# Sums of sampled half tiles: from GpSimd and whole calls to pieces on VectorE

## The edit

GpSimd only gathers and stores. One `Samples` object with one set of buffers serves all stages; half tiles are numbered 0 to 31 across the batches. Beside the attentions each half's sums are cut into 24 pieces of two heads or less (10 for the scores, 14 behind the softmax), which VectorE runs one by one in given steps of the attention's heads; where a step drains banks of the coming head, the pieces stand ahead of the drains. The cross attention of batch 1 is written out head by head instead of as a loop. Beside it lie the sums of halves 0 to 7 and the gathers of 0 to 9; beside the mixture the sums of 8 to 12 and the gathers of 10 to 13; the self attention's first part has the sums of 13 and 14 and gathers 14 and 15. Half 15 is scored at the start of the positions and put out at the start of the self attention's second part, which has 16 to 18 in pieces. From half 19 on the order is as before.

```diff
+    def piece(self, dve, n, k):
+        j, u = divmod(n, 2)
...
+        if k == 0:
+            dve.wait_ge(self.qw_in[u], 32 * j + 32)
+            dve.wait_ge(self.gathered[u], 16 * self.SS * j + 16 * self.SS)
+        steps.settle()
+        if k < 8:
+            h = 2 * (k // 2)
+            r = slice(h, h + 2)
+            prod = self.prod[:, h % 4:h % 4 + 2, :, :]
+            if k % 2 == 0:
+                q = self.qp[u][:, :].rearrange("p (h d) -> p h d", h=HS)
+                steps.did(dve.tensor_tensor(prod, kv[:, r, :, 0, :], q[:, r, :].unsqueeze(2).to_broadcast([P, 2, 2 * NK5, HD]),
+                                            ALU.mult))
+            else:
+                steps.did(dve.tensor_reduce(s10[:, r, :, :].rearrange("p h k m -> p h (k m)"), prod, X, ALU.add))
...
+        else:
+            h, part = 2 * ((k - 12) // 3), (k - 12) % 3
+            prod = self.prod[:, h % 4:h % 4 + 2, :, :]
+            if part == 0:
...
+                steps.did(dve.tensor_tensor(prod, kv[:, r, :, 1, :], a, ALU.mult))
+            else:
...
+                steps.did(dve.tensor_reduce(self.target(n)[:, h * HD:(h + 1) * HD],
+                                            prod[:, part - 1, :, :].rearrange("p s d -> p d s"), X, ALU.add))
+            if k == self.PIECES - 1:
+                steps.settle()
+                dve.sem_inc(self.o_done[u], 1)
...
             def step(j, u, s, left):
-                if smp and s == S_SCORES and half_at(j, u):
-                    smp.scores(dve, *half_at(j, u))
-                if smp and s == S_OUT and half_at(j, u):
-                    smp.output(dve, *half_at(j, u))
+                row = s < NK and (1, NA) in units[s]
+                mine = sums.get((j * HU + u, s), ()) if sums else ()
+                if not row:
+                    for n, k in mine:
+                        smp.piece(dve, n, k)
                 if s < NK:
                     for ahead, a in units[s]:
                         if left is None or ahead <= left:
                             unit(j, u + ahead, a)
+                if row:
+                    for n, k in mine:
+                        smp.piece(dve, n, k)
...
         @block.gpsimd
         def _(pool):
-            if late:
-                late.gather_halves(pool, late_halves)
-            elif smp:
-                smp.gather(pool)
+            if beside:
+                beside(pool)
...
+        SELF = (0, 1, 1, 2)
+        cross_sums = spread(1, (1, 2, 3, 5, 6, 7, 8, 9, 10, 11, 12, 13, 13, 13, 14), range(8))
+        own_a_sums = spread(1, SELF, (13, 14))
+        own_b_sums = spread(4, (0, 1, 1, 2, 2, 3), (16, 17))
+        last_sums = spread(13, (0, 1, 1, 2, 2, 3), (18,), Samples.SCORED)
+        cross(1, smp=smp, first=0, sums=cross_sums[0], weigh=cross_sums[1], beside=lambda pool: fetches(pool, 0, 10))
+        mixture(1, smp=smp, early=8, scores_at={"start": 8, "k1": 9, "e0_1": 10, "e2_1": 11, "e5_0": 12},
+                output_at={"v1": 9, "e1_1": 10, "e3_1": 11, "e6_0": 12}, beside=lambda pool: fetches(pool, 10, 14))
+        own(1, "1a", part=0, smp=smp, sums=own_a_sums[0], weigh=own_a_sums[1], beside=lambda pool: fetches(pool, 14, 16))
+        positions(1, part=0, smp=smp, scores=(15,))
...
+        own(1, "1b", part=1, smp=smp, first=16, behind=15, sums=sums, weigh=weigh, beside=lambda pool: fetches(pool, 16, 20))
+        positions(1, part=1, smp=smp, done=(19,), beside=lambda pool: fetches(pool, 20, 21))
```

More of the change, by code:

```diff
@@ L481, with __init__ @@
     SS = NS // 2
-    def __init__(self, t, table, qp_dram, idx_dram, wt_dram, out, first, tiles, sums_on_pool=False, into=None):
+    PER = 2 * S // P
+    PIECES, SCORED = 24, 10
+    def __init__(self, t, tables, qp_dram, idx_dram, wt_dram, out):
         HS, SS = self.HS, self.SS
-        self.sums_on_pool, self.into = sums_on_pool, into
-        self.pool_steps, self.sums_done, self.a_done = t.sem("pool_steps"), t.sem("sums_done"), t.sem("a_done")
-        self.table, self.drams, self.first, self.tiles = table, (qp_dram, idx_dram, wt_dram, out), first, tiles
+        self.into = None
+        self.tables, self.drams = tables, (qp_dram, idx_dram, wt_dram, out)
         self.rows = [t.sb(f"rows{i}", [P, SS, 2 * PAIR]) for i in range(2)]
@@ L494, in __init__ @@
         self.s5, self.red = t.sb("s5", [P, HS, NK5]), t.sb("sred", [P, HS, 1])
-        self.o = None if into else [t.sb(f"so{i}", [P, HS * HD]) for i in range(2)]
+        self.o = [t.sb(f"so{i}", [P, HS * HD]) for i in range(2)]
         self.idx_in, self.qw_in, self.gathered = t.sems("idx_in", 2), t.sems("qw_in", 2), t.sems("gathered", 2)
         self.steps_sem, self.s_done, self.e_done = t.sem("sample_steps"), t.sem("s_done"), t.sem("e_done")
-        self.o_done, self.o_free, self.stored = t.sems("so_done", 2), t.sems("so_free", 2), t.sems("so_stored", 2)
+        self.o_done, self.stored = t.sems("so_done", 2), t.sems("so_stored", 2)
@@ L499, in __init__ @@
         self.passed = t.sem("samples_passed")
[L501 to L552, removed]
@@ L554, in gather_halves, with target, fetch @@
-    def gather_halves(self, pool, halves):
-        for n in halves:
-            j, u = divmod(n, 2)
+        self.steps = Steps(None, self.steps_sem, 0)
+        self.steps.begin(0)
+    def target(self, n):
+        j, u = divmod(n, 2)
+        return self.into(j, u) if n >= self.PER else self.o[u][:, :]
+    def fetch(self, pool, n, part):
+        j, u = divmod(n, 2)
+        if part == 0:
             pool.wait_ge(self.idx_in[u], 16 * j + 16)
@@ L561, in gather_halves, with store, load_first, load_idx @@
             pool.sem_inc(self.passed, 1)
[L562 to L571, removed]
+        table = self.tables[n // self.PER].rearrange("(n a) -> n a", a=1)
+        for s in range(part * self.SS // 2, (part + 1) * self.SS // 2):
+            pool.indirect_dma_start(self.rows[u][:, s, :], None, table,
+                                    bass.IndirectOffsetOnAxis(self.idx[u][:, s:s + 1], 0)).then_inc(self.gathered[u], 16)
+    def store(self, pool, n):
+        j, u = divmod(n, 2)
+        W = self.HS * HD
+        pool.wait_ge(self.o_done[u], j + 1)
+        pool.sem_inc(self.passed, 1)
+        pool.dma_start(self.drams[3][j * P:(j + 1) * P, u * W:(u + 1) * W], self.o[u][:, :]).then_inc(self.stored[u], 16)
+    def load_first(self, act, n):
+        self.load_idx(act, n)
+        self.load_idx(act, n + 1)
+        self.load_qw(act, n)
+    def load_idx(self, eng, n):
+        j, u = divmod(n, 2)
         SS = self.SS
-        eng.dma_start(self.idx[u][:, :], self.drams[1][bass.ds((j + self.first) * P, P), u * SS:(u + 1) * SS]).then_inc(self.idx_in[u], 16)
-    def load_qw(self, eng, j, u):
+        eng.dma_start(self.idx[u][:, :], self.drams[1][j * P:(j + 1) * P, u * SS:(u + 1) * SS]).then_inc(self.idx_in[u], 16)
+    def load_qw(self, eng, n):
+        j, u = divmod(n, 2)
         qp_dram, _, wt_dram, _ = self.drams
         SS, W = self.SS, self.HS * HD
-        r = bass.ds((j + self.first) * P, P)
+        r = slice(j * P, (j + 1) * P)
         eng.dma_start(self.wt[u][:, :, :].rearrange("p s a -> p (s a)"), wt_dram[r, 2 * u * SS:2 * (u + 1) * SS]).then_inc(self.qw_in[u], 16)
@@ L585, in views @@
         return kv, self.wt[u][:, :, :].rearrange("p (h k) m -> p h k m", h=self.HS)
[L587 to L628, removed]
@@ L630, in scores @@
-    def scores(self, dve, j, u):
+    def piece(self, dve, n, k):
+        j, u = divmod(n, 2)
         HS, s5, red, s10 = self.HS, self.s5[:, :, :], self.red[:, :, :], self.s10
         kv, w = self.views(u)
-        self.steps = Steps(dve, self.steps_sem, 8 if self.sums_on_pool else 16)
-        self.steps.begin(2 * j + u)
+        steps = self.steps
+        steps.eng = dve
+        if k == 0:
[12 more added lines that the diff above has]
+                steps.did(dve.tensor_reduce(s10[:, r, :, :].rearrange("p h k m -> p h (k m)"), prod, X, ALU.add))
+        elif k == 8:
+            steps.did(dve.tensor_tensor(s10[:, :, :, :], s10[:, :, :, :], w, ALU.mult))
+            steps.settle()
+            steps.did(dve.tensor_tensor(s5, s10[:, :, :, 0], s10[:, :, :, 1], ALU.add))
+        elif k == 9:
+            steps.did(dve.tensor_reduce(red, s5, X, ALU.max))
+            steps.settle()
+            steps.did(dve.tensor_tensor(s5, s5, red.to_broadcast([P, HS, NK5]), ALU.subtract))
+            steps.settle()
+            dve.sem_inc(self.s_done, 1)
+        elif k == 10:
+            dve.wait_ge(self.e_done, n + 1)
+            steps.did(dve.tensor_reduce(red, s5, X, ALU.add))
+            steps.settle()
+            steps.did(dve.reciprocal(red, red))
+        elif k == 11:
+            steps.did(dve.tensor_tensor(s5, s5, red.to_broadcast([P, HS, NK5]), ALU.mult))
+            steps.settle()
+            steps.did(dve.tensor_tensor(self.a10[:, :, :, :], w, s5.unsqueeze(3).to_broadcast([P, HS, NK5, 2]), ALU.mult))
+        else:
+            h, part = 2 * ((k - 12) // 3), (k - 12) % 3
```

(212 more changed lines are left out.)

28 lines of the change are left out of this document (5 added, 23 removed).

## The program it belongs to

```python
off = einsum(Qp, Woff) + boff                  # 5 offsets for each query and head
loc_x = mod(ref + off + loc, sign_lens)
x0 = floor(ix); dx = ix - x0; i0 = x0; i1 = i0 + 1
sk = 0.5 * (w0 * gather(Kh, i0) + w1 * gather(Kh, i1))
sv = 0.5 * (w0 * gather(Vh, i0) + w1 * gather(Vh, i1))
scores = einsum('bhqd,bhqkd->bhqk', Qh / sqrt(HD), sk)
ctx = einsum('bhqk,bhqkd->bhqd', softmax(scores), sv)
```

## The kernel as it stood

| what | value |
|---|---|
| median of 3 runs | 4121.45 us (4117.11 to 4122.94) |
| profiled execution, its own time | 4121.71 us |
| its span in the profile | 4119.8 us |
| TensorE (PE) busy | 3502.0 us, 85% |
| VectorE (DVE) busy | 2159.8 us, 52% |
| ScalarE (ACT) busy | 1341.6 us, 33% |
| GpSimd (POOL) busy | 1608.4 us, 39% |

### One profiled run, no edit

One profiled execution on the slowest core, in us unless ns is written; L12 is line 12 of the kernel. 1 busy time (PEld: TensorE's weight loads), 2 busy tenths in 40 slices (PEclk: granted clock), 3 DMA queues, 4 the chain that ended last, 5 costly groups with the idle time before them and its releaser, 6 DMA issues. The chain is left out here.

```text
span 4119.8 us, 40923 instructions
## 1 busy us (share of the span) xinstructions
PE 3502.0 (85%) x13568; PEld 1864.3 (45%) x13568; DVE 2159.8 (52%) x3640; ACT 1341.6 (33%) x1686; POOL 1608.4 (39%) x1602
## 2 busy tenths in 40 slices
PE   8999799999899899759999989994948746886976
PEld 6777333333578433333333337771323223333444
DVE  4432566655433455456555536764646754554553
ACT  2110155555310255305444442002523412341332
POOL 1111000000000000037887857775717747777750
PEclk9999799999899899869999999996977867998987
DMA  5554422220331222243323325324425436222210
GB/s 192 159 169 124 87 47 45 38 41 19 121 113 41 67 52 61 97 108 73 83 66 87 68 74 175 119 89 96 104 82 117 107 104 171 73 53 85 53 55 13
DMA packets 373948, 363.42 MB, mean 88 GB/s; under 512 B 241872, under 2 KB 249104, under 8 KB 373408
## 3 DMA queue, kind: packets, MB, share of 16 engines
q1 hardware_dynamic: 304800, 218.56, 20.2%
q0 software_dynamic: 55168, 136.70, 12.2%
q10 hardware_dynamic: 13824, 6.17, 0.6%
HBM read 260.32 MB, written 100.96 MB: 88 GB/s over the span
## 5 line engine op out<-in xcount | busy, mean ns | idle before, releaser
L967 DVE TENSOR_REDUCE cross_mx<-cross_ps_a 128x1 f32<-128x512 f32 x1024 | 659.5, 686 | 420.9 <-PE cross_ps_a L862 417.8
L563 POOL DMA_INDIRECT late_rows<-table,late_idx x640 | 653.3, 1021 | 279.8 <-issue 194.0
L939 ACT ACTIVATE cross_p<-cross_ps_b 128x1024 f32<-128x1024 f32 x512 | 523.9, 1023 | 532.4 <-PE cross_ps_b L886 529.2
L872 PE MATMUL cross_ps_o<-cross_p,cross_v 128*33 128x512 f32 x2048 | 547.4, 613 | 0.3
L1548 POOL IOTA pos_pos_i<- 128x320 int32 x2 | 1.7, 863 | 1265.8 <-POOLq L86 1265.8
L862 PE MATMUL cross_ps_a<-cross_kst,cross_qst 96*128 96x512 f32 x1024 | 372.8, 442 | 95.0 <-DVE cross_oT L1014 58.7
L886 PE MATMUL cross_ps_b<-cross_qst,cross_kst 97*128 97x512 f32 x1024 | 376.3, 449 | 4.8 <-PE cross_ps_o L872 4.8
L508 POOL DMA_INDIRECT cross_rows<-table,cross_idx x320 | 302.6, 946 | 197.9 <-DMA cross_idx<-idx 97.0
L886 PEld LDWEIGHTS cross_ps_b<-cross_qst,cross_kst 97*128 97x128 f32 x1024 | 155.6, 191 | 393.6 <-issue 390.7
L862 PEld LDWEIGHTS cross_ps_a<-cross_kst,cross_qst 96*128 96x128 f32 x1024 | 204.0, 199 | 220.0 <-DVE cross_mx L967 116.1
L508 POOL DMA_INDIRECT moe_rows<-table,moe_idx x240 | 256.2, 1068 | 87.0 <-issue 72.8
(11 more groups left out here) (485 smaller groups left out, 5961.5 us busy)
## 6 DMA issues: line engine op xcount, KB each, us to landing
table<-proj_kv POOLq DMA_DIRECT2D x32, 512.0 KB
cross_kst<-k_hi SPq DMA_DIRECT2D x64, 256.0 KB
moe_raw<-in_L_ffn_W_experts SPq DMA_DIRECT2D x16, 1024.0 KB
late_rows<-table,late_idx POOLq DMA_INDIRECT x640
v<-proj_vo POOLq DMA_DIRECT2D x8, 1056.0 KB, 5.8
cross_v<-v SPq DMA_DIRECT2D x32, 264.0 KB, 6.7
proj_x<-in_ctxT SPq DMA_DIRECT2D x8, 1024.0 KB
k_hi<-proj_kh POOLq DMA_DIRECT2D x8, 1024.0 KB, 4.8
```

The source lines that it names most:

```text
L563: pool.indirect_dma_start(self.rows[u][:, s, :], None, self.table.rearrange("(n a) -> n a", a=1), bass.IndirectOffsetOnAxis(self.idx[u][:, ...
L872: mm = pe.matmul(ps_o[u % 2][64 * i:64 * i + V1, :], v[u][:, s if KT == 1 else 2 * s + i, :], p[s % PR][:, i * HALF:(i + 1) * HALF], start ...
L939: act.activation(p[s % PR][:, :], ps_b[s % 2][:, :], ACT.Exp, scale=SCALE).then_inc(exp_done[s % 2], 1)
L967: dve.tensor_reduce(mx[:, a, i:i + 1], ps_a[i][:, :], X, ALU.max).then_inc(a_free[i], 1)
```

## Timing with the edit

Faster: a run takes 2.3% less time than it did.

The kernel after takes 4024.85 us (median of 4 runs, 4021.85 to 4026.91), the kernel before 4122.19 us (4 runs): ratio 0.9765, 95% interval 0.9748 to 0.9782. Some 97 us are gained. The profiled execution took 4025.23 us, its span is 4023.1 us.

A forecast was written before the change was run, and what follows sets the result against it. TensorE was taken to pace the second batch's cross attention, losing time through VectorE's wait for GpSimd's sums, and GpSimd's gathers to limit its mixture. 4121 - 12 - 58 gave about 4050 us, range 4010 to 4090.

The forecast's parts named there:

- Cross attention: Second batch's cross attention: TensorE loses time through VectorE, which waits in order behind GpSimd's sums; 642 us falls to some 630.
- the 12 us gained: Cross attention of the second batch: 642 us with sums, 624 without in the first batch; some 630 us expected after.
- its twin in the first batch: Same stage of the first batch, without sums, used as price: cross attention 624 us, mixture of experts 305 us.
- The pieces fit: Cross attention: sums bring VectorE about 112 us, making it 73% busy; a piece of about 0.7 us fits between two drains.
- The way to the other side: VectorE's late pieces starve TensorE about 0.5 us in some 200 slots, clock falls; costs 100 us, near 4150 us; slower: 0.06.
- Mixture: Second batch's mixture: GpSimd's gathers are the limit; 160 instead of 240 take about 229 us, stage 379 to 321, 58 us gained.
- as they are: Self attentions and tail left unpriced: half tiles 13 to 15 move to VectorE, later ones keep numbers and gathers per stage.

## Looking back

### Why the prediction was right, and where its terms were off

4050 us were forecast, 4024.85 measured, inside the range of 4010 to 4090. The main cause is what was forecast: GpSimd had too much to do beside two stages, and the change took it out of their way. With GpSimd's large sums left out alone, the cross attention of the kernel before fell from 646.1 to 602.5 us; with two halves' gathers put back beside the mixture, that of the kernel after rose from 326.9 to 354.9 us. The size of the gain was off: some 70 us were forecast and 97 came, 25 more in the cross attention, 10 fewer in the mixture, 17 in a self attention that was not priced, and 5 lost elsewhere.

**Cross attention: mechanism right, size a third of the true one.** The prediction held that TensorE loses time there through VectorE, which waits in order for GpSimd's sums. It does: with GpSimd's large sums left out (two small additions per half in place of each) and the loop and the gathers as before, the stage falls from 646.1 to 602.5 us and every steady head to the 35.6 to 35.8 us of the first batch. The wait arises because a half tile costs GpSimd 77.6 us (from one half's scores to the next, 1970.3 to 2047.9 us: 40 gathers of 0.95 us with 0.30 us between them, about 50 us, and 25 us of sums), and TensorE's two heads 71.2 us. The gathers and the two products of the sums in the kernel before, and for comparison the first product in VectorE's whole call beside the mixture (busy us, mean ns | idle before; the 20.4 us are one wait at the last half):

```profile
L508 POOL DMA_INDIRECT cross_rows<-table,cross_idx x260 | 245.8, 946 | 82.9 <-issue 77.1 <-POOL cross_s L606 5.5 <-DVEq L675 0.3
L600 POOL TENSOR_TENSOR cross_prod<-cross_rows,cross_qp 128x1280 f32<-128x1280 f32 x14 | 41.0, 2927 | 0.7
L619 POOL TENSOR_TENSOR cross_prod<-cross_rows,cross_a 128x1280 f32<-128x1280 f32 x16 | 37.6, 2348 | 21.2 <-DVEq L675 20.4
L645 DVE TENSOR_TENSOR moe_prod<-moe_rows,moe_qp 128x1280 f32<-128x1280 f32 x12 | 17.9, 1489 | 21.4 <-DMA moe_rows<-table,moe_idx 20.8 <-DVE moe_lo L1365 0.2 <-DVE moe_acc L1405 0.2
```

The Trainium skill ("GPSIMD Engine Reference", Engine selection) has GpSimd about twice as slow as VectorE on elementwise operations of two inputs; here the product of 1280 elements takes 2927 ns on GpSimd and 1489 on VectorE, 1.97 times.

The term that failed is the 12 us gained. The stage with sums was measured against its twin in the first batch, the same stage without sums, and the twin's end was set at 1072 us, about where 16 heads of 35.6 us would end. But the last two heads are shorter (31.6 and 22.7 us, since no coming head's banks are to be drained): the last one ends at 1052 us and the mixture's first load is at 1055.6. The twin takes 607.3 us, not 624, and the stage with sums 646.1, not 642, so the difference is 39 us, not 18. Of the 27 us between 12 and 39 the bounds make 21; the other 6 were kept back when 630 us were taken, 6 above the twin. That 37.1 came so near to 39 is in part luck: the twin takes 5.5 us longer to the end of its first head, and the stage now ends behind the gathers of halves 8 and 9 (with these two gathered beside the mixture it was 7.3 us shorter).

**The pieces fit: right.** VectorE was to take the sums at 73% busy without holding TensorE up. The sums brought it 112 us, as forecast, over the whole stage 470.4 of 609.0 us (77%). From the second head on it is busy 416.7 of 520 us (80%), and all steady heads take 35.6 us. The price of one piece was forecast as about 0.7 us; in the stage the large pieces take 0.72 to 0.82 us, two of their four kinds being:

```profile
L602 DVE TENSOR_REDUCE smp_so<-smp_prod 128x32 f32<-128x320 f32 x64 | 46.2, 721 | 0.4
L597 DVE TENSOR_TENSOR smp_prod<-smp_rows,smp_a 128x640 f32<-128x640 f32 x32 | 26.2, 818 | 0.3
```

**The way to the other side did not come.** Late drains were to starve TensorE and lower its clock. In pieces they don't; with the same sums on VectorE in whole calls (7 us for a half's scores, 9 us for its output) the stage took 737.3 us and the kernel 4208.78 us, 2.2% slower than before. So the cut into pieces is what makes the move to VectorE a gain.

**Mixture: right, 58 us forecast, 47.5 measured.** GpSimd's gathers bound the stage: with halves 8 and 9 gathered there again it took 354.9 us instead of 326.9 and ended with the last gather, 15 us after VectorE. These 28.0 us are what the two halves' gathers cost there. The other 19.5 us are a thing that the prediction did not price, the sums of the last half gathered, which stood behind its gathers at the end of the stage before and now lie in the self attention: from the start of the last gather to the end of the stage 29.8 us passed before, and 10.6 us with the gathers put back. The forecast of 160 gathers in about 229 us was near (174.0 us busy and 48.5 between them). The size was off in part by the same wrong bound: the first batch's mixture takes 321.6 us, not 305, and the stage before 374.4, not 379; the stage now takes 326.9 us, 5 more than its twin and 6 more than the 321 forecast. With both stages set at their rightly cut twins the sum would have been 4121 - 39 - 53, about 4030 us.

**Self attentions: "as they are" was wrong for the second part, by 17.1 us.** There the sums were on VectorE before, in whole calls, and the three heads that held them took 27 to 29 us instead of 10. The diff cuts them into pieces; that was read as keeping the same work and not priced. The gain was held to 17 us by the gathers of half 19, for which the stage now waits at its end; 4.6 us of it went to the positions ahead of it, at whose end half 15's output now stands. This is read from the two traces alone; no run took the pieces out of this stage.

### What to carry to other kernels

An engine that drains another's buffers could be 80% busy here because what was put beside the drains was cut into pieces of 0.72 to 0.82 us; the same work in calls of 7 and 9 us cost more than all that the move was to bring. Lengths between these were not run. Where a stage is priced by a twin, cut both at their last instruction in the trace, not at a count of steady steps: the last steps of a pipeline can be shorter, and here the wrong bounds hid 21 of the 39 us. And where an engine gathers for later stages, look whether a stage ends with its last gather, or with what must still be done with it: spread the gathers over the stages in which that engine has time left.

### What the runs showed of the hardware

A short stand of TensorE can cost more than itself. With the sums on VectorE in whole calls, after gaps of 5.42 and 6.82 us in one head its granted clock was 0.50 for some 8 and 6 us, four matmuls of 512 columns took 1.92 us where they take 1.05, and the head lost 19.8 us for 12.2 us of standing still. GpSimd's large sums did not slow VectorE's drains: a drain takes 686 ns beside them and without them. Whether the drains slowed the sums no run shows.
